# Three broadcast tensor instructions of a graph-network kernel split into eight one-tile tensor_scalar instructions each

## The chip, the cores and the metric

The kernel runs on one core of one Trainium2 chip. The metric is the device time of one launch in microseconds (us), median of three runs.

## What is computed

One message-passing layer of a graph network over 12500 nodes and 200000 edges, 64 features, all in float32. The edges are sorted by `dst`. Cut to what matters:

```python
h = jnp.maximum(_layernorm(x, axis=-1), 0.0)
msg = jnp.concatenate([h[src], edge_attr], axis=1)
msg = _mlp(msg, ...)                       # three relu layers, layer norm, one linear
agg = segment_sum(msg, dst, 12500)
out = x + (h + _mlp(concatenate([h, agg, u[0]]), ...))
# _mlp: h = relu(h @ w0 + b0); relu(h @ w1 + b1); relu(h @ w2 + b2)
#       h = (h - mean) / sqrt(var + 1e-5) * g + be;  h @ wo + bo
```

## The kernel before

The edges are worked on in groups of 1024, which are 8 tiles of 128 edges (one edge on each partition, 64 features along the row). There are 196 groups; the last is short. Every engine has its own instruction stream, written out by hand, with semaphores between them, and runs once through `edge_iter` for each group, in a software pipeline.

GpSimd (POOL) does one thing in this part: `gather(k, tiles)` (L374 to L378) issues one indirect DMA for each tile, which fetches the 128 rows `x[src]` of the tile into `raw[:, k, j, :]`. The tile `raw` has two buffers, k = 0 and 1. Before the eight gathers of a group it waits until the indices of that buffer are there (L386, a constant that holds from the start) and until the buffer is free (L387, `s_free[k]`).

VectorE (DVE) runs its `edge_iter` (L592 to L696), in this order: it waits for the landed gathers of group i+1; `bn_stats` of the 8 raw tiles (L618); in 52 of the iterations (the first loop, n from 2 to PARTS // 2 + 1) `bn_stats` of 2 tiles of nodes (L622); `bn_stats` of 8 tiles of the second network stage in PSUM (L628); the one-hot rows of the destinations (L635: `onehot[p, q, w] = (iota[w] == dst_tab[p, q])`); small steps on 18 columns of statistics (L642 to L646); a copy of 8 index columns that the next gathers of this buffer use (L649); the variance (L240, `var_step`); the mean subtraction `rows = raw - mean` (L655), which frees the buffer (`s_free[j]`) for POOL; then `rstd` in steps (L666 to L678) with the four additions of summed windows between them (L610); `shift` (L684); and the normalisation `rows = max(rows, 0) * rstd` (L688), which lets TensorE go on (`s_norm`). In the 52 iterations with nodes three more instructions on 128 columns stand there (L659, L692, L696).

The three instructions named (L635, L655, L688) work on 128 partitions x 512 columns at once. Their second tensor is a 128x8 table, seen as 128x8x64 by a broadcast along the row.

TensorE (PE) transposes the normalised rows (L864), multiplies by the weights of the three layers (L874 and L876, L897, L859), turns the result back (L870) and sums it by windows of destinations (L885). ScalarE (ACT) applies the relus (L457, L474, L443), copies (L447, L464), the square root (L244) and the scaled messages `cen` (L452). SyncE (SP) fetches the edge attributes, two groups ahead. After the last group a node stage of about 120 us follows.

Of the kernel before, what the change touches and what calls it, by code (L numbers as in the profile page):

```python
# [16 lines left out]
def gnn_layer(nc, x, src, dst, edge_attr, packed, out):  # L17
# [13 lines left out]
    ALU, ACT, AX = mybir.AluOpType, mybir.ActivationFunctionType, mybir.AxisListType  # L31

    P = 128
    N, H = x.shape
# [6 lines left out]
    CPG = GROUP // CHUNK  # L41
    WIN = 64
# [31 lines left out]
    NODE_T, RAW_T, OUT_T = 0, NPT, NPT + TILES  # L74
# [5 lines left out]
    with ctx:  # L80
# [14 lines left out]
        dst_tab = sb("dst_tab", [P, CBLK * P, 2])  # L95
        base_row = sb("base_row", [1, CHUNKS], i32)
        rows = sb("rows", [P, 2, 2, TILES, H])
        raw = sb("raw", [P, 2, TILES, H])
# [6 lines left out]
        onehot = sb("onehot", [P, 2, TILES, WIN])  # L105
        bn = sb("bn", [P, ALLT, 6])
        st = sb("st", [P, 7, ALLT])
        rstd = sb("rstd", [P, 2, ALLT])
# [4 lines left out]
        iota = sb("iota", [P, WIN])  # L113
# [106 lines left out]
        def chunks_in(g):  # L220
            return TAILC if isinstance(g, int) and g == GROUPS - 1 else CPG
# [321 lines left out]
        def _(dve):  # L543
# [48 lines left out]
            def edge_iter(i, k, gathered, stage, mid, agg, nodes):  # L592
# [39 lines left out]
                    last.then_inc(s_st, 1)  # L632
                if mid:

                    nc.vector.tensor_tensor(  # L635
                        onehot[:, j, 0:outs, :], iota[:, :].unsqueeze(1).to_broadcast([P, outs, WIN]),
                        dst_tab[:, bass.ds(i * CPG - CPG, chunks_in(i - 1)), :].rearrange("p c t -> p (c t)").unsqueeze(2)
                        .to_broadcast([P, outs, WIN]), ALU.is_equal).then_inc(s_oh, 1)
                if stats:

                    dve.wait_ge(s_st, base + 1)
# [10 lines left out]
                    dve.wait_ge(s_st, base + 3)  # L652
                    var_step(P, lo, hi).then_inc(s_var, 1)
                if gathered is not None:
                    nc.vector.tensor_tensor(rows[:, j, 0, 0:raws, :], raw[:, j, 0:raws, :],  # L655
                                            st[:, 1, RAW_T:RAW_T + raws].unsqueeze(2).to_broadcast([P, raws, H]),
                                            ALU.subtract).then_inc(s_free[j], 1)
                if nodes is not None:
                    nc.vector.tensor_tensor(hs[:, k, :, :], xb, st[:, 1, NODE_T:RAW_T].unsqueeze(2)  # L659
                                            .to_broadcast([P, NPT, H]), ALU.subtract)  # L660
# [24 lines left out]
                                                   ALU.mult, ALU.mult).then_inc(s_rd, 1)  # L685

                if gathered is not None:
                    nc.vector.scalar_tensor_tensor(rows[:, j, 0, 0:raws, :], rows[:, j, 0, 0:raws, :], 0.0,  # L688
                                                   rstd[:, k, RAW_T:RAW_T + raws].unsqueeze(2).to_broadcast([P, raws, H]),
                                                   ALU.max, ALU.mult).then_inc(s_norm, 1)  # L690
                if nodes is not None:
                    nc.vector.scalar_tensor_tensor(hs[:, k, :, :], hs[:, k, :, :], 0.0,  # L692
                                                   rstd[:, k, NODE_T:RAW_T].unsqueeze(2).to_broadcast([P, NPT, H]),
# [340 lines left out]
```

## Time and profile before

| what | value |
|---|---|
| median of 3 runs | 2185.0 us (2183.26 to 2185.27) |
| span of the profiled execution, first to last instruction | 2170.2 us |
| its own time | not listed apart; the median of the runs is 14.8 us above its span |
| busy share PE, DVE, ACT, POOL | 75%, 61%, 55%, 72% |
| TensorE's mean granted clock | 0.853 |

The profiled execution is one run; its span leaves out what lies before the first and after the last instruction. A share of busy time is an average over the whole span. A row of a timeline gives the start of an instruction in us from the span's start and its duration; an instruction's duration reaches to its last write, so on DVE the next may start before it ends. For POOL a row of `DMA_INDIRECT` is the time in which the engine prepares one gather; the data land later.

### The profile page before, as it was taken

Reading aid. Unit: us, or ns where it says so; the run is one execution under the profiler, and the core shown is the slowest. Engines: PE = TensorE matmul, PEld = TensorE weight load, DVE = VectorE, ACT = ScalarE, POOL = GpSimd, SP = SyncE. Lnnn points to the kernel's source line nnn. Section 1 sums busy time; section 2 is a strip of 40 time slices with the busy share of each in tenths; the row PEclk is TensorE's granted clock in tenths of the full one; section 3 lists DMA queues with packets and bytes.
Section 4 is the critical chain, followed back from the end, with each engine's and each line's share of the span. In section 5 each row is a group of like instructions: output and inputs, shape, how many; then the busy total and the mean of one; then the engine's idle time right before and its main releaser. Section 6 shows DMA issues by size and latency. Waiting matters only on the chain.

```text
span 2170.2 us, 34525 instructions
## 1 busy us (share of the span) xinstructions
PE 1633.8 (75%) x7556; PEld 910.8 (42%) x7556; DVE 1315.9 (61%) x7403; ACT 1184.9 (55%) x2873; POOL 1569.5 (72%) x1607
## 2 busy tenths in 40 slices
PE   5777877767777778677776787787777877777587
PEld 3344444434443344344443444444434444443244
DVE  6666666666656555565565555655655556556745
ACT  4556666556565555555555555555555555555443
POOL 7777777777777777777777777777777777777702
PEclk8988888898889888988889888888888888889789
DMA  5211111121112221222222212222222122222001
GB/s 146 55 49 49 50 48 52 48 52 50 49 50 52 52 50 50 52 52 50 50 50 54 50 50 50 54 50 49 50 54 50 50 51 53 50 50 54 22 17 43
DMA packets 163365, 111.39 MB, mean 51 GB/s; under 512 B 30384, under 2 KB 138196, under 8 KB 163348
## 3 DMA queue, kind: packets, MB, share of 16 engines
q0 software_dynamic: 50048, 51.35, 11.2%
q1 hardware_dynamic: 113156, 59.23, 9.4%
q10 hardware_dynamic: 144, 0.63, 0.1%
q8 instruction: 6, 0.10, 0.0%
q14 instruction: 11, 0.09, 0.0%
HBM read 107.89 MB, written 3.20 MB: 51 GB/s over the span
## 4 chain that ended last, share of the span: by engine, by line
POOL 29%; DVE 29%; DMA 19%; issue 17%; PE 4%; ACT 1%; POOLq 0%; SPq 0%; DVEq 0%; ACTq 0%
POOL raw L376 29%; DMA raw<-in_x_dram,idx 18%; DVE bn L628 8%; DVE bn L618 8%; DVE rows L655 5%; DVE st L642 1%; DVE idx L649 1%; DVE st L240 1%; DVE st L643 1%; DVE onehot L635 1%; PE l L955 1%; PE l L962 1%; DVE st L646 1%; PE l L967 1%; PE tb L978 1%
## 5 line engine op out<-in xcount | busy, mean ns | idle before, releaser
L376 POOL DMA_INDIRECT raw<-in_x_dram,idx x1564 | 1534.7, 981 | 499.9 <-issue 446.6
L618 DVE BATCH_NORM_STATS2 bn<-raw 128x6 f32<-128x64 f32 x1564 | 217.3, 212 | 759.1 <-DMA raw<-in_x_dram,idx 758.2
L859 PE MATMUL l<-h,w 128*128 128x512 f32 x392 | 296.4, 847 | 452.7 <-ACT h L474 451.8
L244 ACT ACTIVATE st<-st,eps 128x18 f32<-128x18 f32 (+2 forms) x211 | 65.1, 308 | 496.1 <-DVE st L240 493.3
L859 PEld LDWEIGHTS l<-h,w 128*128 128x128 f32 x392 | 68.7, 220 | 613.9 <-ACT h L474 612.2
L443 ACT ACTIVATE h<-l,w 128x512 f32<-128x512 f32 x196 | 134.5, 686 | 314.0 <-PE l L859 314.0
L874 PE MATMUL l<-xT,w 128*128 128x512 f32 x392 | 271.5, 782 | 0.0
L885 PE MATMUL agg<-onehot,cen 128*64 128x64 f32 x3128 | 224.5, 225 | 23.5 <-ACT cen L452 22.1
L452 ACT ACTIVATE cen<-t2b,shift,rstd 128x63 f32<-128x63 f32 x780 | 239.8, 422 | 2.7 <-DVE shift L684 2.7
L452 ACT ACTIVATE cen<-t2a,shift,rstd 128x63 f32<-128x63 f32 x784 | 241.1, 422 | 0.0
L885 PEld LDWEIGHTS agg<-onehot,cen 128*64 128x64 f32 x3128 | 197.4, 138 | 61.7 <-ACT cen L452 44.1
L897 PE MATMUL l<-h,w 128*128 128x512 f32 x392 | 220.2, 643 | 0.4 <-ACT h L457 0.3
L864 PEld LDWEIGHTS ta<-ident,rows 128*128 128x128 f32 x782 | 130.9, 189 | 205.8 <-DVE rows L688 179.8
L876 PE MATMUL l<-xT,w 128*128 128x512 f32 x392 | 211.9, 622 | 0.0
L864 PE MATMUL ta<-ident,rows 128*128 128x128 f32 x782 | 180.7, 375 | 22.5 <-DVE rows L688 22.4
L610 DVE TENSOR_TENSOR node_in<-node_in,agg 64x64 f32 x782 | 155.7, 199 | 23.4 <-PE agg L885 2.6
L457 ACT ACTIVATE h<-l,w 128x512 f32<-128x512 f32 x196 | 138.6, 707 | 53.6 <-PE l L876 53.0
L876 PEld LDWEIGHTS l<-xT,w 128*128 128x128 f32 x392 | 91.6, 234 | 135.8 <-issue 124.9
L849 PEld LDWEIGHTS tb<-ident,rows 128*128 128x128 f32 x782 | 98.6, 142 | 108.8 <-issue 107.9
L447 ACT ACTIVATE xT<-ta 128x512 f32<-128x512 f32 x196 | 116.7, 595 | 46.9 <-PE ta L864 46.8
L474 ACT ACTIVATE h<-l,w 128x512 f32<-128x512 f32 x196 | 133.1, 679 | 4.5 <-PE l L897 3.1
L688 DVE SCALAR_TENSOR_TENSOR rows<-rows,rstd 128x512 f32<-128x512 f32 x196 | 133.9, 683 | 0.2
(145 smaller groups left out, 2054.8 us busy)
## 6 DMA issues: line engine op xcount, KB each, us to landing
rows<-in_edge_attr_dram SPq DMA_DIRECT2D x195, 256.0 KB, 2.9
raw<-in_x_dram,idx POOLq DMA_INDIRECT x1564
xn<-in_x_dram SPq DMA_DIRECT2D x6, 512.0 KB
out_dram<-res SPq DMA_DIRECT2D x12, 256.0 KB, 2.1
nat<-in_src_dram SPq DMA_DIRECT2D x1, 768.0 KB
nat<-in_dst_dram SPq DMA_DIRECT2D x1, 768.0 KB
w<-in_weights_dram ACTq DMA_DIRECT2D x1, 614.0 KB, 4.2
rows<-in_edge_attr_dram SPq DMA_DIRECT2D x1, 64.0 KB
```

Of the source, the lines that this page charges most:

```text
L376: pool.indirect_dma_start(out=raw[:, k, j, :], out_offset=None, in_=x, in_offset=bass.IndirectOffsetOnAxis(ap=idx[:, k, j:j + 1], axis=0)) ...
L452: last = act.activation(cen[:, k, q, 0:H - 1], ps_t2[k][:, q * H:(q + 1) * H - 1], ACT.Identity, scale=rstd[:, 1 - k, OUT_T + q:OUT_T + q ...
L457: act.activation(h0[:, 0:n], ps_l0[:, 0:n], ACT.Relu, bias=bias1[:, 0:1]).then_inc(s_h0, 1)
L610: nc.vector.tensor_tensor(win, win, ps_agg[0:H, k * AW + c * WIN:k * AW + (c + 1) * WIN], ALU.add).then_inc(s_add, 1)
L618: last = nc.vector.bn_stats(bn[:, RAW_T + q, :], raw[:, j, q, :])
L628: last = nc.vector.bn_stats(bn[:, OUT_T + q, :], ps[:, q, :])
L859: pe.matmul(ps_l2[:, 0:m], wl2[:, :], h1[:, 0:m], start=True, stop=True).then_inc(s_l2, 1)
L864: last = pe.transpose(ps_ta[:, c * P:(c + 1) * P], rows[:, k, 0, 2 * c:2 * c + 2, :].rearrange("p t d -> p (t d)"), ident[:, :])
L874: pe.matmul(ps_l0[:, 0:n], wl0e[:, :], xT[:, GROUP // 2:GROUP // 2 + n], start=True, stop=False)
L876: pe.matmul(ps_l0[:, 0:n], wl0h[:, :], xT[:, 0:n], start=False, stop=True).then_inc(s_l0, 1)
L885: last = pe.matmul(ps_agg[0:H, o:o + WIN], cen[:, k, 2 * c + t, :], onehot[:, k, 2 * c + t, :], start=(t == 0), stop=(t == 1))
L897: pe.matmul(ps_l1[:, 0:n], wl1[:, :], h0[:, 0:n], start=True, stop=True).then_inc(s_l1, 1)
```

## The change

Each of the three broadcast instructions becomes a loop over the tiles of the group: `tensor_scalar` on one tile of 128x64, with the value of each partition as a scalar operand that is read from the table (a 128x1 column). The last instruction of each loop gives the semaphore signal that the one instruction gave. Operations, operands and results are the same. In the one-hot loop the column's address depends on the loop counter.

```diff
-                    nc.vector.tensor_tensor(
-                        onehot[:, j, 0:outs, :], iota[:, :].unsqueeze(1).to_broadcast([P, outs, WIN]),
-                        dst_tab[:, bass.ds(i * CPG - CPG, chunks_in(i - 1)), :].rearrange("p c t -> p (c t)").unsqueeze(2)
-                        .to_broadcast([P, outs, WIN]), ALU.is_equal).then_inc(s_oh, 1)
+                    for q in range(outs):
+                        last = nc.vector.tensor_scalar(onehot[:, j, q, :], iota[:, :],
+                                                       dst_tab[:, bass.ds(i * CPG - CPG + q // 2, 1), q % 2:q % 2 + 1],
+                                                       None, ALU.is_equal)
+                    last.then_inc(s_oh, 1)
...
-                    nc.vector.tensor_tensor(rows[:, j, 0, 0:raws, :], raw[:, j, 0:raws, :],
-                                            st[:, 1, RAW_T:RAW_T + raws].unsqueeze(2).to_broadcast([P, raws, H]),
-                                            ALU.subtract).then_inc(s_free[j], 1)
+                    for q in range(raws):
+                        last = nc.vector.tensor_scalar(rows[:, j, 0, q, :], raw[:, j, q, :], st[:, 1, RAW_T + q:RAW_T + q + 1],
+                                                       None, ALU.subtract)
+                    last.then_inc(s_free[j], 1)
...
-                    nc.vector.scalar_tensor_tensor(rows[:, j, 0, 0:raws, :], rows[:, j, 0, 0:raws, :], 0.0,
-                                                   rstd[:, k, RAW_T:RAW_T + raws].unsqueeze(2).to_broadcast([P, raws, H]),
-                                                   ALU.max, ALU.mult).then_inc(s_norm, 1)
+                    for q in range(raws):
+                        last = nc.vector.tensor_scalar(rows[:, j, 0, q, :], rows[:, j, 0, q, :], 0.0,
+                                                       rstd[:, k, RAW_T + q:RAW_T + q + 1], ALU.max, ALU.mult)
+                    last.then_inc(s_norm, 1)
```

Nothing moves on PE, ACT, POOL or SP. On DVE the order stays, and each of the three places grows from one row to eight. The first place, DVE in iteration 2 (written out before the loops), from the statistics to the subtraction, before:

```order
L618 BN_STATS bn<-raw 128x6 x8
L628 BN_STATS bn<-t2b 128x6 x8
L635 TENSOR_TENSOR onehot<-iota,dst_tab 128x512
L642 TENSOR_TENSOR st<-bn 128x16
L643 TENSOR_TENSOR st<-bn 128x16
L645 SCALAR_TENSOR_TENSOR st<-st,bn 128x16
L646 SCALAR_TENSOR_TENSOR st<-st 128x16
L649 COPY idx<-src_tab 128x8
L240 SCALAR_TENSOR_TENSOR st<-st 128x16
L655 TENSOR_TENSOR rows<-raw,st 128x512
```

The same place with the change:

```order
L618 BN_STATS bn<-raw 128x6 x8
L628 BN_STATS bn<-t2b 128x6 x8
L636 TENSOR_SCALAR onehot<-iota,dst_tab 128x64 x8
L643 TENSOR_TENSOR st<-bn 128x16
L644 TENSOR_TENSOR st<-bn 128x16
L646 SCALAR_TENSOR_TENSOR st<-st,bn 128x16
L647 SCALAR_TENSOR_TENSOR st<-st 128x16
L650 COPY idx<-src_tab 128x8
L240 SCALAR_TENSOR_TENSOR st<-st 128x16
L657 TENSOR_SCALAR rows<-raw,st 128x64 x8
```

The two big instructions have become two runs of eight, at the same places. In the loops a register instruction (the column's address) stands ahead of each of the eight one-hot instructions, where one stood before.

The second place, DVE at the end of an iteration of the first loop (with nodes), before:

```order
L678 TENSOR_TENSOR rstd<-st 128x18
L679 REGISTER_ALU
L684 SCALAR_TENSOR_TENSOR shift<-st,rstd 128x8
L688 SCALAR_TENSOR_TENSOR rows<-rows,rstd 128x512
L692 SCALAR_TENSOR_TENSOR hs<-hs,rstd 128x128
```

The same place with the change:

```order
L680 TENSOR_TENSOR rstd<-st 128x18
L681 REGISTER_ALU
L686 SCALAR_TENSOR_TENSOR shift<-st,rstd 128x8
L691 TENSOR_SCALAR rows<-rows,rstd 128x64 x8
L695 SCALAR_TENSOR_TENSOR hs<-hs,rstd 128x128
```

Here too one row became eight, and nothing else moved.

## Rows read from the trace of the kernel before

**Rows 1.** The page: busy time; costliest groups (busy, mean ns; idle before, releaser).

```profile
PE 1633.8 (75%) x7556; PEld 910.8 (42%) x7556; DVE 1315.9 (61%) x7403; ACT 1184.9 (55%) x2873; POOL 1569.5 (72%) x1607
...
L376 POOL DMA_INDIRECT raw<-in_x_dram,idx x1564 | 1534.7, 981 | 499.9 <-issue 446.6
L618 DVE BATCH_NORM_STATS2 bn<-raw 128x6 f32<-128x64 f32 x1564 | 217.3, 212 | 759.1 <-DMA raw<-in_x_dram,idx 758.2
...
L244 ACT ACTIVATE st<-st,eps 128x18 f32<-128x18 f32 (+2 forms) x211 | 65.1, 308 | 496.1 <-DVE st L240 493.3
...
L443 ACT ACTIVATE h<-l,w 128x512 f32<-128x512 f32 x196 | 134.5, 686 | 314.0 <-PE l L859 314.0
```

**Rows 2.** Timeline of POOL, one period: start us, us, what [idle before <-releaser].

```profile
1003.83 0.94 POOL L376 DMA_INDIRECT raw<-in_x_dram,idx  x1 [0.31 <-issue]
1005.07 1.18 POOL L376 DMA_INDIRECT raw<-in_x_dram,idx  x1 [0.30 <-issue]
1006.55 0.94 POOL L376 DMA_INDIRECT raw<-in_x_dram,idx  x1 [0.30 <-DVE rows L655]
...
1010.29 0.94 POOL L376 DMA_INDIRECT raw<-in_x_dram,idx  x1 [0.30 <-issue]
1011.54 0.95 POOL L376 DMA_INDIRECT raw<-in_x_dram,idx  x1 [0.30 <-issue]
```

**Rows 3.** Timeline of DVE, the same period.

```profile
1002.47 1.11 DVE L618 BATCH_NORM_STATS2 bn<-raw 128x6 f32<-128x64 f32 x8 [4.04 <-DMA raw<-in_x_dram,idx]
...
1004.55 0.67 DVE L635 TENSOR_TENSOR onehot<-iota,dst_tab 128x512 f32<-128x512 f32 x1
1005.14 0.18 DVE L642 TENSOR_TENSOR st<-bn 128x18 f32<-128x18 f32 x1
1005.24 0.18 DVE L643 TENSOR_TENSOR st<-bn 128x18 f32<-128x18 f32 x1
1005.35 0.19 DVE L645 SCALAR_TENSOR_TENSOR st<-st,bn 128x18 f32<-128x18 f32 x1
...
1005.76 0.69 DVE L655 TENSOR_TENSOR rows<-raw,st 128x512 f32<-128x512 f32 x1
...
1012.75 1.11 DVE L618 BATCH_NORM_STATS2 bn<-raw 128x6 f32<-128x64 f32 x8 [4.10 <-DMA raw<-in_x_dram,idx]
```

**Rows 4.** POOL's groups in 60 to 590 us (with nodes), then in 640 to 2020 us.

```profile
L376 POOL DMA_INDIRECT raw<-in_x_dram,idx x403 | 403.1, 1000 | 127.9 <-issue 113.8 <-DVE rows L655 14.0
...
L376 POOL DMA_INDIRECT raw<-in_x_dram,idx x1071 | 1040.1, 971 | 341.1 <-issue 305.8 <-DVE rows L655 35.4
```

**Rows 5.** Timelines of POOL and DVE near the start, where long DVE instructions meet gathers.

```profile
8.13 1.54 POOL L376 DMA_INDIRECT raw<-in_x_dram,idx  x1 [0.30 <-issue]
12.97 1.96 POOL L376 DMA_INDIRECT raw<-in_x_dram,idx  x1 [0.30 <-issue]
33.97 1.44 POOL L376 DMA_INDIRECT raw<-in_x_dram,idx  x1 [0.30 <-issue]
...
8.46 1.09 DVE L562 CAST natf<-nat 128x1792 f32<-128x1792 int32 x1
12.09 2.02 DVE L566 TENSOR_TENSOR natf<-natf,base_f 128x1792 f32<-128x1792 f32 x1
14.03 0.24 DVE L573 TENSOR_SCALAR lnw<-drop,w 64x64 f32<-64x64 f32 x1
33.90 0.69 DVE L688 SCALAR_TENSOR_TENSOR rows<-rows,rstd 128x512 f32<-128x512 f32 x1
```

**Rows 6.** Timelines: two tensor_scalar instructions of DVE, and the gathers that they meet.

```profile
18.98 0.94 POOL L376 DMA_INDIRECT raw<-in_x_dram,idx  x1 [0.30 <-issue]
1037.38 0.94 POOL L376 DMA_INDIRECT raw<-in_x_dram,idx  x1 [0.30 <-issue]
...
19.66 0.28 DVE L584 TENSOR_SCALAR w<-w 64x64 f32<-64x64 f32 x1
1038.04 0.28 DVE L675 TENSOR_SCALAR st<-st 128x18 f32<-128x18 f32 x1
```

## The prediction

> **What bounds the kernel now.** The page's busy shares come first: no engine is full, and POOL with 72% is not even the busiest [rows 1]. But POOL has only one kind of work in the edge stage, 1564 gathers of 981 ns on average, and their "idle" time is 499.9 us, of which 446.6 us is "issue": it waits for nothing that the profile shows. The timeline of POOL tells what that is: between any two gathers lie the same 0.30 us [rows 2]. So POOL runs gather after gather, 0.94 + 0.30 = 1.25 us each, and is full although it counts as 72% busy. DVE by contrast sits idle 759.1 us before its first statistics, for the landing of the gathers [rows 1], 4.04 us and 4.10 us in the period shown [rows 3].
>
> The period of a group is 1012.75 - 1002.47 = 10.28 us [rows 3]. Eight gathers at 1.25 us make 9.98 us (1010.29 - 1006.55 = 3.74 us for three of them, [rows 2]). What is left, 0.3 us, is one gather in eight that takes 1.18 us instead of 0.94 us [rows 2].
>
> One row invites another reading: the gather at 1006.55 is put down to DVE's L655, which ends at 1005.76 + 0.69 = 1006.45, as if POOL waited for the free buffer. But DVE starts on a group at 1012.75, and that is 2.46 us after the gather at 1010.29, which is therefore the last of its group; the next group starts at 1011.54 [rows 2, 3]. The buffer for that group was freed at 1006.45, 5.1 us before. The wait belongs to POOL's instruction queue, which runs ahead of the engine, not to the engine. So the release has 5.1 us to spare, and I take the period to be POOL's own.
>
> **Why one gather in eight is long.** The long gather starts at 1005.07 while L635 (1004.55 to 1005.22) runs on DVE [rows 2, 3]. The same is seen with other long instructions: a gather at 33.97 starts inside L688 (33.90 to 34.59) and takes 1.44 us; it ends 0.82 us after that instruction. A gather at 12.97 starts inside L566 (to 14.11), takes 1.96 us and ends 0.82 us after it [rows 5]. All these DVE instructions read two tensors in SBUF. The gather at 1003.83, which starts inside the `bn_stats` of L618 and L628, stays at 0.94 us [rows 2, 3]. So a gather must read its indices near its start, and cannot while a DVE instruction with two SBUF tensors reads. Behind L635 it even waits through the small two-tensor steps L642 and L643: it ends at 1006.25, 1.03 us after L635, not 0.82; the first place where DVE pauses for a semaphore is at L645 (1005.35), and there it gets in.
>
> The mean of POOL's group measures the whole loss. Against 944 ns: in 60 to 590 us, 403 gathers x (1000 - 944) = 22.6 us over 50 groups, 0.45 us a group; in 640 to 2020 us, 1071 x (971 - 944) = 28.9 us over 134 groups, 0.22 us a group [rows 4]; over all, 1564 x 37 ns = 58 us [rows 1]. That is all that a change of these DVE instructions can win on POOL.
>
> The Trainium skill, SBUF — State Buffer, section "Who interferes with whom", says that VectorE and GpSimd share one pair of SBUF ports: an instruction with two SBUF inputs contends with GpSimd's reads. By that rule L635, L655 and L688 each stop a gather that starts under them. The rows agree (an end 0.82 us behind the DVE instruction's, twice).
>
> **The change, term by term.**
>
> 1. *DVE's own time.* Eight `bn_stats` of 64 columns take 1.11 us [rows 3], with the next one starting 0.128 us after the last ((1.11 - 0.21) / 7; 212 ns is one, [rows 1]); L635 with 512 columns lets L642 start after 0.59 us. That is 1.03 ns a column and 0.062 us for each instruction. A CAST of 1792 columns takes 1.09 us and a two-tensor instruction of the same size 2.02 us [rows 5], so one-input instructions from SBUF to SBUF run two columns at a time. If the new ones do, each costs 0.062 + 0.033 = 0.095 us, eight 0.76 us against 0.59; at one column at a time 8 x 0.128 = 1.02 us. So DVE grows by 0.17 us (bound 0.43 us) at three places, 0.5 us (bound 1.3 us) a group, under 4.0 us of idle time before L618 [rows 3]. I price it at nothing.
> 2. *Who waits for that.* The buffer's release moves by 0.35 to 0.9 us and has 5.1 us. ACT's root waits for DVE's L240 493.3 us in all [rows 1], 2.5 us a group, so ACT is ahead by that much; ACT waits for PE's L859 another 314.0 us, 1.6 us a group. The normalised rows may come 1.3 us later inside this. DVE's cover would be gone only past about 1.6 us. Nothing.
> 3. *Address instructions.* Eight instead of one stand ahead of the one-hot instructions in the loops. They run on DVE's sequencer beside 2.1 us of statistics (1002.47 to 1004.55, [rows 3]). Nothing; at worst the eight are spaced by them, which is inside the bound of term 1 doubled.
> 4. *POOL, the term that counts.* The two-tensor reads vanish, but the new form can exclude a gather in another way. Two rows show that such an instruction and a gather exclude each other in the gather's last part too: L675, an 18-column tensor_scalar which otherwise takes 0.16 us, starts at 1038.04 and ends at 1038.32, exactly when the gather of 1037.38 ends; L584, 64 columns with a scalar operand from memory, starts at 19.66 and ends at 19.94, where the gather of 18.98 ends at 19.92 [rows 6]. In the other direction the CAST of 8.46 to 9.55 catches a gather begun at 8.13, which ends 0.12 us after it, 0.60 us late [rows 5]. A run of eight lasts 7 x 0.095 + 0.19 = 0.86 us; if it begins while a gather is finishing it is held to that gather's end, and then the next gather starts, 0.30 us later, inside the run. So each of the three runs meets one gather's start: three collisions a group where there is one now.
>    The Trainium skill, VectorE: DVE Perf Modes, section "The perf-mode tier table (the rule you actually need)", gives fp32 `tensor_scalar` from SBUF to SBUF two elements a cycle and `tensor_tensor` one, by the use of both read ports; by it the sum has the three collisions, and without it none (the first rival's lower end). CAST against L566 and the two rows of tensor_scalar agree with the page.
>    What one costs is not in the trace. Lower end: the gather gets in at once, 0 us. Row L573, a 64-column tensor_scalar behind L566, points this way: the gather was let in at L566's end although L573 had begun at 14.03 [rows 5]. Upper end: the run holds the port to its end, some 0.4 us (0.86 - 0.30 - 0.1). I take 0.15 us, one to two instructions of the run, as the gather at 1005.07 lost 0.2 us behind L642 and L643 [rows 2, 3]. Three collisions: 0.45 us a group.
>
> **Sum.** In the 52 groups with nodes 0.45 us stands against 0.45 us now: nothing. In the other 143 it is 0.45 - 0.22 = 0.23 us more, 33 us. The gathers outside keep their times. 2170.2 + 33 = 2203 us of span; the median of the runs lies 14.8 us above the span, which gives **2218 us**. I say 2215.
>
> **Rivals.**
>
> - *The runs let the gathers in* (faster). If each of the three collisions costs 0.05 us (the gather takes the first gap between two short instructions), the loss is 0.15 us a group: 52 x 0.30 + 143 x 0.07 = 26 us less, 2159 us; with no loss 2130 us. For it: L573. Against it: L642 and L643 held a gather off although they are short. It decides below 0.09 us a collision (52 x 0.45 + 143 x 0.22 = 55 us now, over 195 x 3). Chance 0.27.
> - *Each run locks POOL out to its end* (much slower). 0.4 us x 3 = 1.2 us a group, against 0.45 and 0.22: 52 x 0.75 + 143 x 0.98 = 179 us more, 2364 us; with 0.3 us each 121 us more, 2306 us. For it: the durations of neighbours overlap (0.19 us long, 0.095 us apart), so the port need never be seen free; the CAST held a gather off to its end. Chance 0.23. The Trainium skill, SBUF — State Buffer, section "Who interferes with whom", has it that whichever issues first gets the pair for the whole instruction and the other fully blocks; the CAST, L675 and L584 agree, and whether it holds across a run of short instructions no row shows.
> - *DVE becomes the bound.* If the new instructions came every 0.25 us, the three runs would add 3 x (2.0 - 0.59) = 4.2 us, more than the 4.0 us of idle time, and TensorE would wait already before. Nothing in the rows puts a 64-column instruction above 0.13 us apart. Chance 0.03, inside the slower cases.
> - *No difference* (within 0.2%, 4.4 us, about what a measurement of this kernel can tell from no change): a collision costs 0.09 us by chance, or the change swaps one for another. Chance 0.10.
>
> **How the numbers follow.** Forecast (0.10 to 0.25 us a collision, about 2190 to 2275 us) 0.37; locked out and DVE-bound together 0.26; let in 0.27; no difference 0.10. Faster 0.27, same 0.10, slower 0.63. The range reaches from the middle of the faster case, 2155 us, to 0.35 us a collision, 2335 us. The forecast case's own range is 2190 to 2275 us.
>
> **What would show it.** In the profile after: POOL's idle time still 0.30 us between gathers and the mean of its group above 981 ns (forecast near 1000 ns: 944 + 450 / 8). Gathers that start inside a run of tensor_scalar longer than 0.94 us, three a group; with the lockout rival they are 1.3 us long; in the faster case the mean falls under 970 ns. DVE's idle time before L618 still above 2.5 us a group and the buffer's release far ahead of its use. I am wrong in the main point if the period changes while the gathers' durations do not, or if POOL's gaps grow above 0.30 us.

## The result, and the profile after

| what | before | after |
|---|---|---|
| median, same chip | 2185.03 us (2183.26 to 2185.27) | **2129.31 us** (2127.82 to 2130.55) |
| ratio | | 0.9747, 95% interval 0.9733 to 0.9761 |
| profiled execution: span | 2170.2 us | 2125.9 us |
| its own time | not listed | 2127.82 us |
| TensorE's mean granted clock | 0.853 | 0.892 |

The change makes the kernel 55.7 us faster. The forecast was 30 us slower, and 2129 us lies below its whole range. The case that came about is the first rival at its lower end, "with no loss 2130 us".

The page of the kernel after, the busy times and the groups that answer to [rows 1]:

```profile
PE 1560.8 (73%) x7556; PEld 872.2 (41%) x7556; DVE 1764.1 (83%) x11507; ACT 1192.5 (56%) x2873; POOL 1519.2 (71%) x1607
...
L376 POOL DMA_INDIRECT raw<-in_x_dram,idx x1564 | 1484.5, 949 | 502.5 <-issue 482.5
L618 DVE BATCH_NORM_STATS2 bn<-raw 128x6 f32<-128x64 f32 x1564 | 217.3, 212 | 264.2 <-DMA raw<-in_x_dram,idx 258.4
...
L443 ACT ACTIVATE h<-l,w 128x512 f32<-128x512 f32 x196 | 134.5, 686 | 247.6 <-PE l L862 247.6
...
L244 ACT ACTIVATE st<-st,eps 128x18 f32<-128x18 f32 (+2 forms) x211 | 64.8, 307 | 211.9 <-DVE st L240 211.2
```

Read the gathers first. The mean falls from 981 ns [rows 1] to 949 ns, and 1534.7 - 1484.5 = 50.2 us of gather time is gone. POOL's idle time is as before (499.9, now 502.5 us): the gap of 0.30 us between gathers has not moved. So 50.2 of the 58 us of loss that the prediction found on POOL have been won back, and POOL shows no other gain. The two profiled executions differ by less than the medians, 44.3 us of span against 55.7 us; the section on why the prediction was wrong comes back to this.

DVE pays for it. Its busy time grows from 1315.9 to 1764.1 us, and its idle time before L618 falls from 759.1 us [rows 1] to 264.2 us. This costs the kernel nothing, since DVE was not the bound. With its busy share of 83% it looks the busiest, and POOL at 71% still sets the period.

The groups of POOL in 60 to 590 us (with nodes) and in 640 to 2020 us, which answer to [rows 4]:

```profile
L376 POOL DMA_INDIRECT raw<-in_x_dram,idx x417 | 395.8, 949 | 135.2 <-issue 121.3 <-DVE rows L657 13.9
...
L376 POOL DMA_INDIRECT raw<-in_x_dram,idx x1068 | 1010.2, 946 | 341.1 <-issue 338.3 <-DVE rows L657 2.7
```

Both stretches lost their surplus: 1000 to 949 ns and 971 to 946 ns, where 944 ns was taken for an undisturbed gather. The timelines of POOL and DVE in one group after, which answer to [rows 2, 3] (an x8 row of DVE is a run of eight pieces, first start to last end):

```profile
1017.14 0.94 POOL L376 DMA_INDIRECT raw<-in_x_dram,idx  x1 [0.30 <-issue]
1018.38 0.96 POOL L376 DMA_INDIRECT raw<-in_x_dram,idx  x1 [0.30 <-issue]
1020.90 0.94 POOL L376 DMA_INDIRECT raw<-in_x_dram,idx  x1 [0.30 <-issue]
...
1017.90 1.50 DVE L636 TENSOR_SCALAR onehot<-iota,dst_tab 128x64 f32<-128x64 f32 x8
1019.19 0.21 DVE L643 TENSOR_TENSOR st<-bn 128x18 f32<-128x18 f32 x1
1019.86 1.43 DVE L657 TENSOR_SCALAR rows<-raw,st 128x64 f32<-128x64 f32 x8
1021.21 0.25 DVE L668 RECIPROCAL st<-st 128x18 f32<-128x18 f32 x1
```

Two things are to be seen. First, the gather at 1018.38 starts inside the one-hot run (1017.90 to 1019.40) and takes 0.96 us; the one at 1020.90 starts inside the subtraction run and takes 0.94 us. The collisions that the prediction forecast do happen, three a group: in the whole trace 588 gathers of 196 groups start inside one of the runs, and they take 0.949 us (one-hot), 0.945 us (subtraction) and 0.960 us (normalisation) on average, the longest 1.03 us. So one costs 0 to 0.02 us on average. Second, the one-hot run lets L643 start after 1019.19 - 1017.90 = 1.29 us and the subtraction run lets L668 start after 1.35 us, so a piece comes every **0.16 to 0.17 us**; the prediction said 0.095 us, with 0.128 us as its bound.

### The profile page after: what moved, and what is told of

It is laid out like the page before. It is cut to its first block, busy times and chain, and to the rows that moved or that the text cites. A ratio compares the mean times of both kernels' runs of the same rounds, so it can differ in the third digit from the quotient of the medians.

```text
span 2125.9 us, 39945 instructions
## 1 busy us (share of the span) xinstructions
PE 1560.8 (73%) x7556; PEld 872.2 (41%) x7556; DVE 1764.1 (83%) x11507; ACT 1192.5 (56%) x2873; POOL 1519.2 (71%) x1607
## 4 chain that ended last, share of the span: by engine, by line
POOL 45%; issue 22%; DVE 22%; PE 5%; DMA 3%; DVEq 1%; ACT 0%; POOLq 0%; ACTq 0%
POOL raw L376 45%; DVE onehot L636 4%; DVE rows L657 4%; DVE bn L628 3%; DVE bn L618 3%; DMA raw<-in_x_dram,idx 3%; DVE rows L691 3%; DVE node_in L610 1%; PE l L958 1%; PE l L965 1%; DVEq L601 1%; PE l L970 1%; PE tb L981 1%; PE ta L981 1%; DVE idx L650 1%
## 5 line engine op out<-in xcount | busy, mean ns | idle before, releaser
L376 POOL DMA_INDIRECT raw<-in_x_dram,idx x1564 | 1484.5, 949 | 502.5 <-issue 482.5
L618 DVE BATCH_NORM_STATS2 bn<-raw 128x6 f32<-128x64 f32 x1564 | 217.3, 212 | 264.2 <-DMA raw<-in_x_dram,idx 258.4
L862 PE MATMUL l<-h,w 128*128 128x512 f32 x392 | 229.9, 670 | 237.4 <-ACT h L474 235.9
L867 PE MATMUL ta<-ident,rows 128*128 128x128 f32 x782 | 162.6, 343 | 246.0 <-DVE rows L691 245.9
L636 DVE TENSOR_SCALAR onehot<-iota,dst_tab 128x64 f32<-128x64 f32 x1564 | 298.4, 296 | 0.0
L691 DVE TENSOR_SCALAR rows<-rows,rstd 128x64 f32<-128x64 f32 x1564 | 293.2, 275 | 0.1
L657 DVE TENSOR_SCALAR rows<-raw,st 128x64 f32<-128x64 f32 x1564 | 283.1, 283 | 0.0
L877 PE MATMUL l<-xT,w 128*128 128x512 f32 x392 | 273.5, 790 | 0.0
L867 PEld LDWEIGHTS ta<-ident,rows 128*128 128x128 f32 x782 | 102.9, 168 | 415.6 <-DVE rows L691 415.4
L443 ACT ACTIVATE h<-l,w 128x512 f32<-128x512 f32 x196 | 134.5, 686 | 247.6 <-PE l L862 247.6
L879 PE MATMUL l<-xT,w 128*128 128x512 f32 x392 | 231.4, 675 | 0.0
L862 PEld LDWEIGHTS l<-h,w 128*128 128x128 f32 x392 | 59.8, 192 | 398.6 <-ACT h L474 395.3
L900 PE MATMUL l<-h,w 128*128 128x512 f32 x392 | 220.1, 643 | 0.7 <-ACT h L457 0.7
L244 ACT ACTIVATE st<-st,eps 128x18 f32<-128x18 f32 (+2 forms) x211 | 64.8, 307 | 211.9 <-DVE st L240 211.2
```

The source lines that it names most:

```text
L376: pool.indirect_dma_start(out=raw[:, k, j, :], out_offset=None, in_=x, in_offset=bass.IndirectOffsetOnAxis(ap=idx[:, k, j:j + 1], axis=0)) ...
L618: last = nc.vector.bn_stats(bn[:, RAW_T + q, :], raw[:, j, q, :])
L636: last = nc.vector.tensor_scalar(onehot[:, j, q, :], iota[:, :], dst_tab[:, bass.ds(i * CPG - CPG + q // 2, 1), q % 2:q % 2 + 1], None, AL ...
L657: last = nc.vector.tensor_scalar(rows[:, j, 0, q, :], raw[:, j, q, :], st[:, 1, RAW_T + q:RAW_T + q + 1], None, ALU.subtract)
L691: last = nc.vector.tensor_scalar(rows[:, j, 0, q, :], rows[:, j, 0, q, :], 0.0, rstd[:, k, RAW_T + q:RAW_T + q + 1], ALU.max, ALU.mult)
L862: pe.matmul(ps_l2[:, 0:m], wl2[:, :], h1[:, 0:m], start=True, stop=True).then_inc(s_l2, 1)
```

## The experiments

Each kernel ran beside its own runs of the kernel before. That one's median was 2189.25 us in the set of e1 to e4, 2174.69 us in the set of e5 to e8 and 2184.56 us in the set of e9 to e12; within a set its runs agree within 0.2%. Kernels e3, e4 and e6 to e10 ran once each. Two theories stood at first, called P and K. **P, position**: a gather loses time only if its start falls under a long DVE instruction that reads two tensors in SBUF, and what is paid hangs on where the three long instructions fall in POOL's period. **K, kind**: the one-hot instruction alone does the damage, and pieces in its place end it wherever the others stand. Behind e4 came a third question: what makes a *run* of short instructions transparent.

### One part alone: the one-hot (e1, e12) and the change once more (e11)

e1 takes only the first hunk of the change: the one-hot in eight pieces, subtraction and normalisation as before.

> The kernel before with only the one-hot (L635) split into eight. Theory P (phase): POOL's chain of gathers is the bound, and a group loses time only where a long DVE instruction with two SBUF tensors (L635, L655 or L688) covers a gather's start; the split changes which one covers it. From the timeline after, a run of eight takes 8 x 0.162 = 1.30 us against 0.59, so L655 and L688 come 0.71 us later. In the 143 groups without nodes L688 then lies at 8.6 to 9.3 us behind the group's last gather and covers the gather start at 8.74: 0.45 us lost a group. In the 52 with nodes nothing is covered. Time about 2129 + 143 x 0.45 = 2193 us, no faster than before, with long gathers under L688 and none under the one-hot. Rival K (kind): the one-hot alone did the harm and its split alone gives the gain: about 2130 us. Rival S (each split gives its share): about 2165 us.

Measured: 2128.25 us (2126.12 to 2129.13), ratio 0.9718 (0.9701 to 0.9734). That missed P's number by 65 us and met K's (2130 us): one third of the edit brought the whole gain. The timelines of e1 in one group show why:

```profile
1211.38 0.96 POOL L376 DMA_INDIRECT raw<-in_x_dram,idx  x1 [0.30 <-issue]
1212.64 0.94 POOL L376 DMA_INDIRECT raw<-in_x_dram,idx  x1 [0.30 <-issue]
1213.88 0.94 POOL L376 DMA_INDIRECT raw<-in_x_dram,idx  x1 [0.30 <-DVE rows L656]
1215.13 0.94 POOL L376 DMA_INDIRECT raw<-in_x_dram,idx  x1 [0.30 <-issue]
...
1210.95 1.43 DVE L636 TENSOR_SCALAR onehot<-iota,dst_tab 128x64 f32<-128x64 f32 x8
1212.87 0.69 DVE L656 TENSOR_TENSOR rows<-raw,st 128x512 f32<-128x512 f32 x1
1214.45 0.38 DVE L676 TENSOR_SCALAR st<-st 128x18 f32<-128x18 f32 x1
1215.16 0.69 DVE L689 SCALAR_TENSOR_TENSOR rows<-rows,rstd 128x512 f32<-128x512 f32 x1
```

No gather of this group starts under L656 or L689, and in 640 to 2020 us only 12 of 1067 do (1.05 to 1.39 us long). The subtraction begins 0.23 us behind a gather's start, the normalisation only 0.03 us behind one. I had placed it 0.17 us earlier in POOL's period. The narrow miss has a cause in the rows: L676, otherwise 0.16 us long, is held until the gather of 1213.88 ends at 1214.82, and from there DVE needs 0.33 us to L689 while POOL needs 0.30 us to its next gather. I read this from the rows; no run tested it.

By the same rows a gather seems to need the shared port only near its start and again near its end: from 1215.16 to 1215.85 gather and L689 run together, and neither is longer for it. The gather of 1213.88 holds off L676 in its last part, and that of 1215.13 does not hold off L689 in its first 0.7 us.

The Trainium skill, SBUF — State Buffer, section "Who interferes with whom", calls the shared pair "an exclusive lock" and says of VectorE's 2-port mode that whoever issues first has the pair for the whole instruction and the other blocks fully. For these gathers the rows do not bear out a hold over the whole instruction: the one at 1018.38 in the rows after takes 0.96 us while four pieces of the one-hot run start inside it at their usual 0.16 us.

e11 and e12 put the change and the one-hot alone on one chip.

> The changed kernel as it is, beside e12 on one chip: 0.975 of the kernel before, as measured.

> Only the one-hot split, as e1. Both kernels have POOL's chain of gathers as their bound with next to nothing lost on DVE: the same time as e11 within 0.3%. If the two further splits bring anything, this one is slower by it; if the 2.0 us of DVE work less in e12 count for something, it is faster.

Measured: 2132.26 us (2130.95 to 2132.68; ratio 0.9758, 0.9741 to 0.9774) for the change, 2128.6 us (2127.72 to 2130.23; ratio 0.9741, 0.9725 to 0.9757) for the one-hot alone. They are the same within 0.2%; if there is a difference, the one-hot alone is the faster. The split of subtraction and normalisation brings nothing in this place. TensorE's higher clock is not the gain either: the profiled execution of e12 took 2130.2 us at a mean granted clock of 0.866 and that of e11 2132.25 us at 0.894.

### Moving the long instructions with nothing split (e2, e3)

e2 leaves all three long instructions whole and puts 7 short ones ahead of the one-hot, which read PSUM. Gathers that start under these take 0.94 us in its trace (50 of them in 60 to 590 us, none longer than 0.95 us):

```diff
                 if mid:
+                    for q in range(7):
+                        nc.vector.bn_stats(spare[:, q, :], ps[:, q % outs, :])
                     nc.vector.tensor_tensor(
```

> The kernel before, all three long instructions whole, with seven more bn_stats of 64 columns from PSUM into a spare tile ahead of the one-hot: 0.90 us more of DVE work in every group that nobody needs. Theory P: the one-hot then runs 5.4 to 6.1 us behind the group's last gather, L655 6.6 to 7.3, L688 8.8 to 9.5, between the gather starts at 5.0, 6.24, 7.49, 8.74 and 9.98: nearly all of the 55 us come back with no split at all, 2130 to 2140 us. Rival K (the kind of instruction must go): no gain, 2185 us. Rival D (DVE's time counts): 0.9 us x 195 = up to 2360 us.

Measured: 2142.1 us (2140.44 to 2143.69), ratio 0.9786 (0.977 to 0.9803). **Adding seven useless instructions to the kernel before makes it 47 us faster.** The timelines of e2:

```profile
1006.55 0.95 POOL L377 DMA_INDIRECT raw<-in_x_dram,idx  x1 [0.30 <-issue]
1007.80 0.94 POOL L377 DMA_INDIRECT raw<-in_x_dram,idx  x1 [0.30 <-issue]
...
1007.00 0.68 DVE L637 TENSOR_TENSOR onehot<-iota,dst_tab 128x512 f32<-128x512 f32 x1
```

The one-hot now lies between two gather starts, 0.45 us behind one and over before the next. In 640 to 2020 us the mean is 952 ns; for 13 gathers the one-hot still covers the start (1.03 to 1.68 us). With nodes it is still 971 ns, which is 8 of the 14 us that e2 stands above e1 (52 groups x 8 x 20 ns, against 951 ns there).

e3 is the same with 2 instead of 7, so that the one-hot moves by only 0.26 us.

> The same with two extra bn_stats, 0.26 us. Theory P: in the groups without nodes the one-hot covers the gather start at 5.0 with 0.45 us left, as it does now in the groups with nodes: 143 x 0.23 = 33 us more, about 2215 us. In the groups with nodes the one-hot begins just at the gather's start (5.03), so they may gain or not, 10 us either way. Rivals K: 2185 us; D: 2235 us.

Measured: 2201.24 us, 12 us slower than before. The timelines of e3:

```profile
1011.42 1.45 POOL L377 DMA_INDIRECT raw<-in_x_dram,idx  x1 [0.30 <-issue]
...
1011.17 0.67 DVE L637 TENSOR_TENSOR onehot<-iota,dst_tab 128x512 f32<-128x512 f32 x1
```

The collision has become deeper (1.45 us against 1.18 us in [rows 2]), and the gather ends at 1012.87, 1.03 us behind the one-hot's end (1011.84), the number of the kernel before [rows 2, 3]. The mean is 1009 ns in 640 to 2020 us and 963 ns with nodes; so the two stretches react with opposite signs to one shift. The times lie 2 us above P's range for e2 and 14 us below its 2215 us for e3; by K neither should have moved.

### One-hot split and moved (e5)

e5 has the pieces of e1 and the seven instructions of e2. By K the one-hot is harmless, so it should stay at e1's time; by P the subtraction is pushed under a gather's start.

> Only the one-hot split, and seven extra bn_stats (0.90 us) ahead of it. In e1 the subtraction ran 6.47 to 7.15 us behind the group's last gather and the normalisation 8.77 to 9.46, just behind the gather start at 8.74, so nothing was covered. Theory P: 0.90 us later the whole subtraction lies at 7.37 to 8.05 in the 143 groups without nodes and covers the start at 7.49 with 0.56 us left, 0.44 us lost a group (gathers of 1.38 us under the subtraction); with nodes nothing is covered. 2128 + 63 = 2191 us. Rival K (the whole one-hot alone did the harm): 2128 us.

Measured: 2175.22 us (2171.86 to 2176.62), 47 us more than the 2128.25 us of e1 (which came again as 2128.6 us in another set), though P had asked for 63 us more; it is the same as the kernel before of its set (ratio 0.9999, 0.999 to 1.0009). The timelines of e5:

```profile
1003.37 1.34 POOL L377 DMA_INDIRECT raw<-in_x_dram,idx  x1 [0.30 <-issue]
...
1001.77 0.90 DVE L638 TENSOR_SCALAR onehot<-iota,dst_tab 128x64 f32<-128x64 f32 x5
1003.21 0.68 DVE L658 TENSOR_TENSOR rows<-raw,st 128x512 f32<-128x512 f32 x1
```

The gather at 1003.37 starts under L658. In 640 to 2020 us 131 gathers start under L658 and take 1.30 us on average. K falls, by e2 and by this run. This is what the other two splits are good for: with all three in pieces there is no long instruction left that a shift could push under a gather. In e7 below, which shifts the changed kernel by eight such instructions, the gathers stay at 948 ns.

### Which pieces let a gather in (e4, e6, e9, e10)

e4 splits all three places like the change, with two-tensor instructions: the same pieces, and `to_broadcast([P, 64])` of the column as second tensor in place of the scalar operand.

```diff
-                        last = nc.vector.tensor_scalar(onehot[:, j, q, :], iota[:, :],
-                                                       dst_tab[:, bass.ds(i * CPG - CPG + q // 2, 1), q % 2:q % 2 + 1],
-                                                       None, ALU.is_equal)
+                        last = nc.vector.tensor_tensor(
+                            onehot[:, j, q, :], iota[:, :],
+                            dst_tab[:, bass.ds(i * CPG - CPG + q // 2, 1), q % 2:q % 2 + 1]
+                            .rearrange("p c t -> p (c t)").to_broadcast([P, WIN]), ALU.is_equal)
```

> All three long instructions split into eight pieces of 128x64, but pieces with two SBUF tensors (broadcast columns), not a scalar operand. If the kind of operand matters (two SBUF tensors keep the gather off, and back-to-back ones hand over without a gap, as L642 and L643 seem to do behind L635), gathers that start in a run wait for its end, 1.2 to 1.6 us long: 2250 to 2360 us. If the size of a piece matters (a gather gets in between two short instructions, whatever their kind), gathers stay under 1.02 us as in the kernel after: about 2130 us. Pieces are 0.13 us apart if the scalar operand costs the difference to the 0.162 us of the kernel after.

Measured: 2363.06 us, 174 us slower than before. The timelines of e4, in the 640 to 2020 us stretch:

```profile
1206.80 1.77 POOL L376 DMA_INDIRECT raw<-in_x_dram,idx  x1 [0.30 <-issue]
1208.87 1.20 POOL L376 DMA_INDIRECT raw<-in_x_dram,idx  x1 [0.30 <-issue]
...
1206.38 1.16 DVE L636 TENSOR_TENSOR onehot<-iota,dst_tab 128x64 f32<-128x64 f32 x8
1208.08 1.17 DVE L658 TENSOR_TENSOR rows<-raw,st 128x64 f32<-128x64 f32 x8
```

The gather at 1206.80 ends 1.03 us behind the run's end (1207.54), as the one in [rows 2] does behind L635. Eight pieces at 0.134 us apart act here as *one* instruction of 1.16 us. In the one-hot's place all 123 gathers of this stretch that start in the run are held to its end (1.06 to 1.97 us long). In the other two places 97 of 123 are held in each, and 26 are let in, at 1.00 us at most. So splitting is not by itself what helps.

e6 asks whether it is the second tensor: one long instruction of 1024 columns with one tensor and a constant, in the one-hot's place.

```diff
+                    nc.vector.tensor_scalar(wide[:, 1, :], wide[:, 0, :], 1.0, None, ALU.mult).then_inc(s_oh, 1)
```

> The kernel before with one tensor_scalar of 128x1024 on a spare tile (times a constant) in the place of the whole one-hot: one SBUF tensor, two columns a cycle, about as long (0.6 us to the next start). It leaves out the one-hot comparison; the sums of the windows are those of zeros. If only a second SBUF tensor keeps the gather off: no gather is longer than 1.02 us, about 2130 us. If any instruction that uses both ports does, and the pieces of the change were harmless because they are short: the gather that starts at 4.99 us is 1.1 to 1.4 us long as before, about 2185 us.

Measured: 2164.08 us, before 2174.69. The timelines of e6:

```profile
203.99 1.43 POOL L377 DMA_INDIRECT raw<-in_x_dram,idx  x1 [0.30 <-issue]
1004.51 1.02 POOL L377 DMA_INDIRECT raw<-in_x_dram,idx  x1 [0.30 <-issue]
...
203.72 0.67 DVE L638 TENSOR_SCALAR wide<-wide 128x1024 f32<-128x1024 f32 x1
1004.00 0.71 DVE L638 TENSOR_SCALAR wide<-wide 128x1024 f32<-128x1024 f32 x1
```

The gather at 1004.51, which starts late in the instruction, ends at 1005.53, 0.82 us behind it, the number of [rows 5], and has lost only 0.08 us. With nodes the start lies earlier: the gather at 203.99 takes 1.43 us, and the 47 gathers that start under L638 in 60 to 590 us take 1.43 us on average. Neither time of the expectation was met, since without nodes the start falls so late. So one tensor is enough to hold a gather off. (It lets L642 start after 0.64 us with 1024 columns, against 0.59 us with 512 in [rows 3]: two columns at a time, as the prediction took it.)

e9 asks whether it is the kind of instruction: 14 pieces of `tensor_scalar` with a constant, in the one-hot's place.

```diff
+                    for q in range(14):
+                        last = nc.vector.tensor_scalar(wide[:, 1, q * 64:q * 64 + 64], wide[:, 0, q * 64:q * 64 + 64], 1.0, None, ALU.mult)
+                    last.then_inc(s_oh, 1)
```

> The kernel before with fourteen tensor_scalar of 128x64 with an immediate (no scalar operand from memory) on a spare tile in the place of the whole one-hot. It leaves out the one-hot comparison; the sums are those of zeros. Fourteen at 0.095 us (the estimate from the rows before) make a run of 1.33 us, as long as the changed kernel's run of eight at 0.162 us, so L655 and L688 lie where they lie in e1. If the scalar operand's fetch, which is 0.03 to 0.07 us in each piece, is the gap in which a gather gets in, the gather at 4.99 us behind the group's last waits for the run's end, 5.8 us: 1.5 to 1.7 us long, 0.6 to 0.8 us lost a group, 2245 to 2285 us on the scale of e1's chip. If it is the kind of instruction (one SBUF tensor) or the short piece, gathers stay below 1.02 us: about the time of e1, 0.97 of the kernel before.

Measured: 2262.8 us, 78 us slower than before. The timelines of e9:

```profile
1010.21 2.07 POOL L377 DMA_INDIRECT raw<-in_x_dram,idx  x1 [0.30 <-issue]
...
1009.74 1.51 DVE L639 TENSOR_SCALAR wide<-wide 128x64 f32<-128x64 f32 x14
```

The same kind of instruction as in the change, the same 64 columns, and this gather waits past the end of all fourteen (1009.74 to 1011.25): it ends 1.03 us behind them. The pieces stand (1011.16 - 1009.74) / 14 = 0.10 us apart. The differences from the change's one-hot pieces are the constant in place of the operand from memory, with it the spacing of 0.10 us in place of 0.16 us, 14 pieces in place of 8, and a multiplication in place of the comparison.

Not every gather is held. Of the 120 that start in such a run in 640 to 2020 us, 69 wait for its end (1.89 to 2.15 us long). The other 51 get in, most of them almost without loss, and the run is pushed apart instead, here to 1.61 us from 1.51 us:

```profile
1196.58 0.99 POOL L377 DMA_INDIRECT raw<-in_x_dram,idx  x1 [0.30 <-issue]
...
1196.14 1.61 DVE L639 TENSOR_SCALAR wide<-wide 128x64 f32<-128x64 f32 x14
```

So pieces at 0.10 us can hold a gather off to the end of the run, and do so in more than half of the cases; what decides between the two no run shows.

e10 puts a gap into the run that failed in e4: two-tensor pieces for the one-hot, one instruction on PSUM between each two.

```diff
                         last = nc.vector.tensor_tensor(...)
+                        if q < outs - 1:
+                            nc.vector.bn_stats(spare[:, q, :], ps[:, q, :])
```

> Only the one-hot split, into eight two-tensor pieces as in e4, with one bn_stats from PSUM (0.13 us) between any two. If two-tensor pieces keep the gather off only because they follow one another without a gap, the gather that starts in this run is at most 1.1 us long (e4: 1.63 us); if they hold the port whatever lies between, it is 1.6 us or more. L655 and L688 come 1.5 us later than in the kernel before and L655 (7.2 to 7.9 us) covers the start at 7.49: 0.3 to 0.5 us lost there in either case.

Measured: 2183.16 us, before 2184.56; the total says little, since the longer run pushes the whole L660 under the next gather's start. The timelines of e10 say it:

```profile
1000.99 0.94 POOL L377 DMA_INDIRECT raw<-in_x_dram,idx  x1 [0.30 <-issue]
1002.24 1.16 POOL L377 DMA_INDIRECT raw<-in_x_dram,idx  x1 [0.30 <-issue]
1208.65 1.25 POOL L377 DMA_INDIRECT raw<-in_x_dram,idx  x1 [0.31 <-issue]
...
1000.87 0.22 DVE L637 TENSOR_TENSOR onehot<-iota,dst_tab 128x64 f32<-128x64 f32 x1
1001.00 0.23 DVE L642 BATCH_NORM_STATS2 spare<-t2b 128x6 f32<-128x64 f32 x1
1001.14 0.22 DVE L637 TENSOR_TENSOR onehot<-iota,dst_tab 128x64 f32<-128x64 f32 x1
...
1001.90 0.68 DVE L660 TENSOR_TENSOR rows<-raw,st 128x512 f32<-128x512 f32 x1
...
1208.64 0.22 DVE L637 TENSOR_TENSOR onehot<-iota,dst_tab 128x64 f32<-128x64 f32 x1
1208.77 0.20 DVE L647 TENSOR_TENSOR st<-bn 128x18 f32<-128x18 f32 x1
```

The gather at 1000.99 starts inside the run, under a two-tensor piece, and takes 0.94 us. Of the 256 gathers that start in this run in 640 to 2020 us, 225 take at most 1.06 us, in e4 up to 1.97 us. The other 31 take 1.23 to 1.25 us: they start with or under the last piece, behind which the two-tensor steps L647 and L648 follow directly (the gather at 1208.65). It ends 1.04 us behind that piece, as a gather does behind the whole L635. The gather at 1002.24, under the unsplit L660, takes 1.16 us. The same two-tensor pieces hold a gather off when they follow one another directly, and for 0.12 us at most when something else stands between.

### How much cover DVE has left (e7, e8)

The change costs DVE 2.1 us a group, four times what the prediction said. e7 and e8 add 8 and 16 of the PSUM instructions to the changed kernel, at the place of e2.

> The changed kernel with eight extra bn_stats (1.03 us) ahead of the one-hot. DVE sits idle 1.4 us a group without nodes and 0.8 us with nodes in the changed kernel. With DVE as cover: 2129 + 52 x 0.2 = 2140 us, and since no instruction left reads two long tensors, gathers stay below 1.02 us wherever the runs fall. If the changed kernel were bound by DVE: 2129 + 195 x 1.03 = 2330 us.

> The same with sixteen (2.06 us), past the cover: 0.65 us a group without nodes and 1.25 us with nodes, 2129 + 143 x 0.65 + 52 x 1.25 = 2287 us, and DVE's idle time before its first statistics near nothing. If POOL alone counted however long DVE takes: 2129 us.

Measured: 2191.53 us for e7 and 2408.7 us for e8, before 2174.69. Both missed, to the slow side. The page's chain of work that ended last says what became the bound: POOL has 45% of it after the change, 7% in e7 and 0% in e8, and DVE 22%, 64% and 74%. The groups of POOL and DVE in 640 to 2020 us of e7:

```profile
L377 POOL DMA_INDIRECT raw<-in_x_dram,idx x1077 | 1021.0, 948 | 358.9 <-issue 328.6 <-DVE rows L659 30.2
...
L619 DVE BATCH_NORM_STATS2 bn<-raw 128x6 f32<-128x64 f32 x1080 | 149.2, 211 | 17.5 <-DMA raw<-in_x_dram,idx 16.1 <-issue 0.7
L629 DVE BATCH_NORM_STATS2 bn<-t2b 128x6 f32<-128x64 f32 x538 | 77.3, 216 | 45.3 <-PE t2b L875 45.2
L629 DVE BATCH_NORM_STATS2 bn<-t2a 128x6 f32<-128x64 f32 x536 | 76.8, 216 | 42.2 <-PE t2a L875 42.1
```

The gathers are as short as ever (948 ns), so the loss has another source: POOL's idle time is 561.9 us in all, against 502.5 us after. Most of the difference lies in the groups with nodes. In 60 to 590 us it is 426 ns a gather against 324 ns after, 0.8 us a group or 42 us for 52 groups; DVE's idle time before L618 there was only 35 us after the change, 0.7 us a group. In 640 to 2020 us POOL is idle for 333 ns a gather against 319 ns after, 0.1 us a group.

There DVE had 213 us of idle time before L618 after the change, 1.6 us a group, and yet 1.03 us more a group is no longer free. DVE has hardly any idle time left before L619, and 87 us of it now lie before L629, where it waits for TensorE's `t2`. I read this wait as a ring: the pieces ahead of L693 delay the normalised rows, these delay TensorE, and TensorE delays the next group's statistics. No run tests it apart from DVE's own time. In e8 the release of the buffer is the bound:

```profile
L377 POOL DMA_INDIRECT raw<-in_x_dram,idx x968 | 914.3, 945 | 465.9 <-issue 277.1 <-DVE rows L659 188.8
```

This is the group of POOL in 640 to 2020 us of e8. The idle time of DVE before L619 there is 3.6 us, though it still waits 109 us for TensorE before L629. DVE, with that ring, has become the bound, the third rival, which the change alone did not bring about.

## Why the prediction was wrong

*What bounds the kernel: right.* POOL's chain of gathers sets the period; its idle time stayed at 500 to 503 us in all runs but e7 and e8, and the time followed the gathers' mean duration.

*Why one gather in eight is long: right, and all of the gain.* e2 won 47 us by moving the cause away, e3 and e5 lost by moving it in. Of the 58 us that could be won on POOL, 50.2 us went. One premise was too narrow: that it takes two tensors in SBUF. In e6 an instruction with one tensor holds a gather off as well.

*Term 4, the price of a collision: this step failed.* The prediction took 0.15 us for each of three collisions a group. They take place, three a group, and cost 0 to 0.02 us each on average. I chose 0.15 us between "gets in at once" (L573, [rows 5]) and "held to the end of the run", by L642 and L643 behind L635 as the nearest row [rows 2, 3]. That row was true of its own case: those two follow at 0.10 us, like the pieces of e9, and e4 and e9 show that runs that close can hold a gather off to their end. What sets the change's runs apart is their spacing or the operand that makes it: in the one-hot's place runs at 0.134 us held every gather of the stretch and runs at 0.10 us 69 of 120, while runs at 0.16 us, and pieces with a PSUM instruction between, held none before their last piece. The rival "locked out" was therefore a real behaviour of the chip, and a version with constants or with second tensors meets it: a held gather loses 0.26 and 0.83 us in the rows of e4 and 1.13 us in those of e9, and e4 as a whole came out 174 us slower, next to that rival's 179 us. "One to two instructions of the run", as the prediction had it, hardly occurs: in the runs of e4 and e9 in 640 to 2020 us gathers are held to the end or, but for 3, let in for 0.06 us or less.

*Term 1, DVE's own time: mis-sized.* 0.16 us a piece, not 0.095 us (bound 0.128 us). The row taken, a CAST, has no scalar operand from memory. e9, with a constant, comes every 0.10 us, so the column count was right, and the operand from memory is the difference that is left. Eight pieces take 1.30 us against 0.59 us, 2.1 us a group in all against a forecast of 0.5 us and a bound of 1.3 us. DVE's idle time before L618 fell to 264.2 us, 1.3 us a group, where the prediction wanted more than 2.5 us. Had the spacing been seen, term 4 might have been too: the time that makes the piece dearer seems to be what lets the gather in.

*Term 2, who waits: right for this change, by less than thought.* ACT's wait for L240 fell from 493.3 us to 211.2 us and the one for PE from 314.0 us to 247.6 us, and neither reached zero. e7 shows that one more microsecond would have cost.

*Term 3, address instructions: right.* The one-hot run, which has them, lets the next instruction start after 1.29 us, and the subtraction run, which has none, after 1.35 us.

*The 14.8 us between span and median, added as if it were a fixed part: wrong.* After, time and span differ by 1.9 us, and in the later runs of the kernel before by 2.1 to 2.3 us. By that the profiled execution of before was itself a short one, about 2172 us, and the two executions that can be compared differ by 44 us. Where the other 11 us of the medians' difference went no trace shows. This kernel's time moved between 2174.7 and 2189.3 us from set to set; the changed one gave 2129.3 and 2132.3 us, the one-hot alone 2128.25 and 2128.6 us. A kernel whose collisions hang on tenths of a microsecond would be expected to do that; that this is the reason is argued, not shown.

*The chances.* The faster case had 0.27 and was the right mechanism, but its loss was put at half of the present one; without any loss it gave 2130 us, 1 us beside the result. That closeness is luck: the span without loss would have been 2170.2 - 55 = 2115 us and came out at 2125.9 us, and the 14.8 us added to it were 1.9 us; the two errors nearly cancel. The range ended at 2155 us, "the middle of the faster case", and so left out the end of the one rival in which a collision costs nothing. Since one clean outcome was a collision without any loss, the low end belonged at 2130 us.

**Left open.** What DVE does in the extra 0.06 us of a piece with an operand from memory no row shows, so whether the fetch frees the port or only the pause does is not settled; e10 favours the pause. Why pieces at 0.10 us hold some gathers to the end of the run and let others in is not known either. At which spacing between 0.134 and 0.16 us a run begins to let gathers in was not tried. Subtraction or normalisation alone in pieces was not run.

## What to carry to other kernels

When the bound is an engine whose operations follow at one fixed gap, their mean duration against the shortest is the loss, and the rows of the other engine at the long ones' starts name its cause. Before an instruction is split for it, test its position: a few idle instructions ahead of it cost one run and show whether the collision is the whole loss. Here a split helped only where the pieces left gaps; split so, the gathers stayed short wherever the pieces fell (e7, e8), and it is paid with the other engine's time, whose real reserve is less than its idle row says.

## What the runs showed of the hardware that was not expected

- Short DVE instructions that follow directly at 0.134 us (two tensors) or at 0.10 us (constant operand) can hold a gather on POOL off as one long instruction does, to 0.8 to 1.0 us before the gather's end: in 640 to 2020 us all 123 that started in the one-hot run of e4, 97 of 123 in each of its other two runs, and 69 of 120 in e9. Eight `tensor_scalar` with a per-partition operand from memory come every 0.16 us and cost a gather 0 to 0.02 us on average; of the 588 gathers of the changed kernel that start in such a run none takes over 1.03 us. In its second profile (e11) 4 of 595 take 1.18 us.
- A `tensor_scalar` of 64 columns costs 0.10 us with a constant and 0.16 us with a per-partition operand, start to start.
- A gather is held off by a long DVE instruction that is under way at its start, not by one that starts just behind it and is over before the gather's last part. One that began 0.03 us before a 512-column two-tensor instruction of 0.69 us still took 0.94 us, and so it goes in nine traces: 1021 gathers began 0.03 to 0.25 us ahead of such an instruction, and none took over 0.96 us. The longer CAST of [rows 5] (1.09 us) starts 0.33 us behind a gather's start and reaches into its last part, and that gather takes 1.54 us.
